# One side-masked copy for the third tree level, and a new order of rows, decisions and sorting, in an audio tower on eight cores

### Which function is being tuned?

```
def reference(x, ...):
    h = tok(x)                                  # (8, 750, 64) -> (8, 735, 64), taps of 16, real and imaginary weights
    h = h + attn(layernorm(h))                  # two tanh recurrences of 256 units, then a linear layer to 64
    h = h + ffn(layernorm(h))
    return h

def ffn(x):                                     # a tree of 8 levels, 255 nodes, 64 -> 64 in each
    current = jnp.zeros((T,), dtype=jnp.int32)
    for _ in range(DEPTH + 1):
        all_nodes.append(current)
        score = jnp.einsum('td,td->t', flat_x, w1s[current]) + b1s[current]
        all_logits.append(score)
        choice = ((jnp.sign(score) + 1.0) / 2.0).astype(jnp.int32)
        current = current * 2 + choice + 1
    path_weights = jax.nn.gelu(jnp.abs(logits), approximate=False)
    for i in range(DEPTH + 1):
        t_i = jnp.einsum('td,tdo->to', flat_x, w2s[nodes_i]) + b2s[nodes_i]
        out = out + t_i * path_weights[:, i][:, None]
    return out
```

### What was edited?

- The product of level three (`M1`) leaves the four masked copies. The rows are multiplied once more, with the bit of their side alone (`x_side`, from `sel_side`, the sum of the four copies' selectors), and three matmuls use it with one copy of the weights; the weights' three further copies are no longer written.
- Each chunk so has three masks (`MASKS`) in place of two: one more bit spread on TensorE, copy on ScalarE and product on VectorE.
- Rows and decisions: batch 1's statistics and batch 0's scores come a turn or less earlier; rows of batch 1 ahead of batch 2's; decisions are written for both sides by VectorE, with no subtraction in `choose_group`; the agreement of the passes is spread between; GpSimd makes the buckets of batches 1 and 2 in one go.
- Sorting: the cast of `slot` and `spread_slots` move behind the first placement and the first part of the sort; tile groups are found between the second chunk's placements; wide matmuls between go from 12, 4, 6 to 9, 4, 4, 6.

```diff
--- before.py
+++ after.py
@@ -73,7 +73,7 @@
 G_POSITIONS = UPPER + COPIES * LOWER
-UPPER_AT = [(2 + k // 2 - k % 2 * 2, 2 + k % 2 * 2) for k in range(COPIES)]
+UPPER_AT = [(COPIES + k // 2, 2 + k % 2 * 2) for k in range(COPIES)]
 WHOLE, PIECE = 16, 4
@@ -83,8 +83,9 @@
 N_BIAS_LOADS = 2 * 14
-FC_AT, TURNED_AT, SCORED_AT = (38, 43), (42, None), (44, None)
-ROWS_GAPS = (((39, 0), (39, 1), (40, 0), (40, 1), (41, 0), (41, 1)), ((44, 0), (44, 1), (45, 1)))
+FC_AT, TURNED_AT, SCORED_AT = (38, 43), (42, None), (43, None)
+ROWS_GAPS = (((39, 0), (39, 1), (40, 0), (40, 1), (41, 0), (41, 1)), ((43, 1), (44, 0), (44, 1)))
+WAYS_GAP = (44, 1)
 WSCALE = 256.0
@@ -97,10 +98,11 @@
 KEEPS = 2
+MASKS = 3
 WEIGHED = 3
 UNSORT_LAG = 2
 AWAKE_FIRST = (18, 10, 10, 2)
-AWAKE = (12, 4, 6)
+AWAKE = (9, 4, 4, 6)
@@ -276,6 +278,8 @@
         sel = sb("sel", [P, COPIES, SIDES, CH], F16)
+        sel_side = sb("sel_side", [P, SIDES, CH], F16)
+        x_side = sb("x_side", [P, 2, SLOTS], F16)
         xs = sb("xs", [P, 2, SLOTS], F16)
@@ -313,7 +317,7 @@
         p_sort = [pairs23, pairs01, pairs45]
-        p_keep = [pairs67, pairs23] + [pairs45] * (2 * CHUNKS - 2)
+        p_keep = [pairs67, pairs23, pairs67] + [pairs45] * (MASKS * (CHUNKS - 1))
         p_y = [pairs23, pairs01]
...
@@ -390,28 +394,25 @@
-        def choose_group(eng, link, s, batch, by):
+        def choose_group(eng, s, batch, by):
             js = places_of(batch)
-            link(eng.tensor_tensor(way_a[:, js, :, 0], ones_h[:, 0:1].unsqueeze(2).broadcast_to([P, 2, ABOVE]),
-                                   way_a[:, js, :, 1], ALU.subtract))
             eng.tensor_tensor(group[:, js, :].rearrange("p t (a b) -> p t a b", b=2),
                               way_a[:, js, 0, :].unsqueeze(3).broadcast_to([P, 2, 2, 2]), way_a[:, js, 1:, :],
                               ALU.mult).then_inc(s[f"group_by_{by}"], 1)
-        def choose_bucket(eng, link, s, batch, by):
-            js = places_of(batch)
-            at = slice(js.start * GROUPS, js.stop * GROUPS)
-            link(eng.tensor_tensor(way_g[:, at, :, 0], ones_h[:, 0:1].unsqueeze(2).broadcast_to([P, 2 * GROUPS, DECIDED]),
+        def choose_bucket(eng, link, s, js, by):
+            at, n = slice(js.start * GROUPS, js.stop * GROUPS), (js.stop - js.start) * GROUPS
+            link(eng.tensor_tensor(way_g[:, at, :, 0], ones_h[:, 0:1].unsqueeze(2).broadcast_to([P, n, DECIDED]),
                                    way_g[:, at, :, 1], ALU.subtract))
             link(eng.tensor_tensor(in_2[:, at, :], group[:, js, :].rearrange("p t g -> p (t g)").unsqueeze(2).broadcast_to(
-                [P, 2 * GROUPS, 2]), way_g[:, at, 0, :], ALU.mult))
+                [P, n, 2]), way_g[:, at, 0, :], ALU.mult))
             link(eng.tensor_tensor(in_4[:, at, :].rearrange("p t (a b) -> p t a b", b=2),
-                                   in_2[:, at, :].unsqueeze(3).broadcast_to([P, 2 * GROUPS, 2, 2]),
+                                   in_2[:, at, :].unsqueeze(3).broadcast_to([P, n, 2, 2]),
                                    way_g[:, at, 1:3, :], ALU.mult))
             link(eng.tensor_tensor(in_8[:, at, :].rearrange("p t (a b) -> p t a b", b=2),
-                                   in_4[:, at, :].unsqueeze(3).broadcast_to([P, 2 * GROUPS, 4, 2]),
+                                   in_4[:, at, :].unsqueeze(3).broadcast_to([P, n, 4, 2]),
                                    way_g[:, at, 3:, :], ALU.mult))
@@ -605,6 +606,9 @@
                                      base=-CH, pattern=[[-1, COPIES], [-COPIES, SIDES], [0, CH]], channel_multiplier=1))
+            setup(pool.tensor_tensor(sel_side[:, :, :], sel[:, 0, :, :], sel[:, 1, :, :], ALU.add))
+            for k in range(2, COPIES):
+                setup(pool.tensor_tensor(sel_side[:, :, :], sel_side[:, :, :], sel[:, k, :, :], ALU.add))
@@ -676,10 +680,13 @@
                 ways(batch)
-                choose_group(pool, link, s, batch, "pool")
-                choose_bucket(pool, link, s, batch, "pool")
+                choose_group(pool, s, batch, "pool")
+                pool.wait_ge(s["group_by_pool"], batch + 1)
+                if batch == 0:
+                    choose_bucket(pool, link, s, places_of(0), "pool")
+            ways(2)
             pool.wait_ge(s["group_by_dve"], 1)
-            choose_bucket(pool, link, s, 2, "pool")
+            choose_bucket(pool, link, s, slice(places_of(1).start, places_of(2).stop), "pool")
@@ -849,15 +856,7 @@
                     dve.wait_ge(s_w2h, n + 1)
-                    if n < PIECES - 1:
-                        low_part(at, PIECE).then_inc(s_w2p, 1)
-                    else:
-                        link(low_part(at, PIECE))
-                        both = w2_p[:, :, :, :].rearrange("p a (g n) c -> p a g n c", n=G_POSITIONS)
-                        for part in range(2):
-                            last = v.tensor_copy(both[:, part, :, 1:COPIES, :], both[:, part, :, 0:1, :].broadcast_to(
-                                [P, GROUPS, COPIES - 1, CH]))
-                        last.then_inc(s_w2p, 1)
+                    low_part(at, PIECE).then_inc(s_w2p, 1)
                 else:
@@ -904,6 +903,26 @@
                 last.then_inc(s["xt_ready"], 1)
+            def ways_above(s, batch):
+                dve.wait_ge(s["scores_done"], batch + 1)
+                scores = p_above[batch].rearrange("p (t n) -> p t n", n=ABOVE)
+                for side, op in enumerate((ALU.is_le, ALU.is_gt)):
+                    last = v.tensor_scalar(way_a[:, places_of(batch), :, side], scores, 0.0, None, op)
+                return last
+            def ways_under(s, batch):
+                js = places_of(batch)
+                v.tensor_scalar(way_g[:, js.start * GROUPS:js.stop * GROUPS, :, 1],
+                                p_sub[batch].rearrange("p (t n) -> p t n", n=DECIDED), 0.0, None,
+                                ALU.is_gt).then_inc(s["ways_ready"], 1)
+            def token_ways(s, batch):
+                ways_above(s, batch)
+                ways_under(s, batch)
@@ -915,7 +934,10 @@
                     if stage == 2:
-                        return row_variances(s, batch)
+                        row_variances(s, batch)
+                        if (turn, l) == WAYS_GAP:
+                            token_ways(s, 0)
+                        return
                     if stage == 3:
@@ -930,16 +952,6 @@
                 tree_piece()
-            def token_ways(s, batch):
-                dve.wait_ge(s["scores_done"], batch + 1)
-                js = places_of(batch)
-                v.tensor_scalar(way_a[:, js, :, 1], p_above[batch].rearrange("p (t n) -> p t n", n=ABOVE), 0.0, None,
-                                ALU.is_gt)
-                v.tensor_scalar(way_g[:, js.start * GROUPS:js.stop * GROUPS, :, 1],
-                                p_sub[batch].rearrange("p (t n) -> p t n", n=DECIDED), 0.0, None,
-                                ALU.is_gt).then_inc(s["ways_ready"], 1)
@@ -954,14 +966,18 @@
-            def agreement():
-                link(v.tensor_tensor(gap[:, :, :, :], h_e[:, :, 0, :, 0:SEG - 1], h_e[:, :, 1, :, 0:SEG - 1],
-                                     ALU.subtract))
-                link(v.tensor_tensor(gap[:, :, :, :], gap[:, :, :, :], gap[:, :, :, :], ALU.mult))
-                link(v.tensor_scalar(gap[:, :, :, :], gap[:, :, :, :], TOLERANCE ** 2, None, ALU.is_le))
-                v.tensor_reduce(agree[:, :], gap[:, :, :, :].rearrange("p l k j -> p (l k j)"), AX.X,
-                                ALU.add).then_inc(s_agree, 1)
+            def agreement(step):
+                if step == 0:
+                    link(v.tensor_tensor(gap[:, :, :, :], h_e[:, :, 0, :, 0:SEG - 1], h_e[:, :, 1, :, 0:SEG - 1],
+                                         ALU.subtract))
+                if step == 1:
+                    link(v.tensor_tensor(gap[:, :, :, :], gap[:, :, :, :], gap[:, :, :, :], ALU.mult))
+                if step == 2:
+                    link(v.tensor_scalar(gap[:, :, :, :], gap[:, :, :, :], TOLERANCE ** 2, None, ALU.is_le))
+                if step == 3:
+                    v.tensor_reduce(agree[:, :], gap[:, :, :, :].rearrange("p l k j -> p (l k j)"), AX.X,
+                                    ALU.add).then_inc(s_agree, 1)
@@ -977,7 +993,6 @@
                 link(v.tensor_reduce(slot[:, :], places[:, :, :], AX.X, ALU.add))
-                v.tensor_copy(slot_h[:, :], slot[:, :]).then_inc(s["slots_ready"], 1)
@@ -1007,10 +1022,15 @@
                     dve.wait_ge(s["xs_high_ready"], c + 1)
-                n = 2 * c + q
+                n, here = MASKS * c + q, slice(c * CSLOTS, (c + 1) * CSLOTS)
                 dve.wait_ge(s["keep_ready"], n + 1)
+                if q == MASKS - 1:
+                    v.tensor_tensor(x_side[:, :, here], xs[:, :, here],
+                                    keep[:, n % KEEPS, 0, :].unsqueeze(1).broadcast_to([P, 2, CSLOTS]),
```

(114 more changed lines are left out.)

### What does the profiler show before the change?

The page is one execution under the profiler, slowest core; times in us unless marked ns, Lnnn a source line. Parts: engine busy times, 40 slices in busy tenths (PEclk is TensorE's granted clock), DMA queues, the critical chain, the costliest instruction groups (busy, mean ns, idle before and its releaser), DMA issues.

```text
span 129.1 us, 5369 instructions; the slowest of 8 cores (126.4 to 129.1 us)
## 1 busy us (share of the span) xinstructions
PE 113.2 (88%) x2144; PEld 85.7 (66%) x2144; DVE 96.6 (75%) x304; ACT 51.6 (40%) x213; POOL 60.3 (47%) x183
## 2 busy tenths in 40 slices
PE   5999957897896999999979699999999999999830
PEld 2336825785895999998864345586668767877520
DVE  1569366995979988887868979894899299927650
ACT  0761725897474888877740203510310221010000
POOL 7346038998997000001105782003588468647810
PEclk9999999999779999999999958999999999999995
DMA  3876489295077343000000000000000000000002
GB/s 32 158 217 220 77 145 226 52 218 113 5 169 160 105 114 83 10 6 15 10 12 4 0 5 0 0 0 5 0 0 5 0 0 5 0 5 5 0 5 69
DMA packets 9447, 7.28 MB, mean 56 GB/s; under 512 B 4650, under 2 KB 8010, under 8 KB 9418
## 3 DMA queue, kind: packets, MB, share of 16 engines
q1 hardware_dynamic: 8332, 6.86, 23.3%
q10 hardware_dynamic: 1086, 0.04, 0.5%
HBM read 6.59 MB, written 0.20 MB: 53 GB/s over the span
## 4 chain that ended last, share of the span: by engine, by line
PE 48%; DVE 18%; DMA 13%; POOL 6%; ACT 5%; issue 4%; SPq 2%; DVEq 0%; POOLq 0%
PE pairs L1326 47%; DMA early<-weights_dram 7%; DMA w_f<-w_dram 5%; DVE h_lo L800 3%; POOL rs L601 2%; DVE w_f L1012 1%; DVE w_p L832 1%; ACT h_hi L1230 1%; DVE weighed L1026 1%; ACT w_hi L1209 1%; DVE xt L904 1%; DVE xp L785 1%; SPq L454 1%; POOL summed L699 1%; DVE xb L999 1%
## 5 line engine op out<-in xcount | busy, mean ns | idle before, releaser
L1326 PE MATMUL pairs<-h_hi,w_hi 128*128 128x49 f16 x492 | 34.2, 186 | 0.9 <-ACT h_hi L1230 0.6
L1326 PEld LDWEIGHTS pairs<-h_hi,w_hi 128*128 128x128 f16 x492 | 25.2, 97 | 2.3 <-ACT h_hi L1230 1.1
L1230 ACT ACTIVATE h_hi<-pairs 128x98 f16<-128x98 f32 x82 | 21.0, 257 | 13.3 <-PE pairs L1326 12.9
L1326 PE MATMUL pairs<-h_hi,w_lo 128*128 128x49 f16 x324 | 25.8, 186 | 0.2 <-issue 0.2
L1326 PE MATMUL pairs<-h_lo,w_hi 128*128 128x49 f16 x324 | 22.9, 187 | 2.8 <-DVE h_lo L800 2.4
L1326 PE MATMUL pairs<-ident_h 128*128 128x512 f16 (+1 forms) x64 | 18.2, 442 | 1.9 <-POOL ident_h L561 1.6
L1326 PEld LDWEIGHTS pairs<-h_lo,w_hi 128*128 128x128 f16 x324 | 17.2, 98 | 3.8 <-DVE h_lo L800 3.3
L1326 PE MATMUL pairs<-w_p,w_f 128*128 x144 | 18.9, 286 | 0.0
L1326 PEld LDWEIGHTS pairs<-h_hi,w_lo 128*128 128x128 f16 x324 | 18.6, 97 | 0.3 <-issue 0.3
L800 DVE TENSOR_TENSOR h_lo<-h_f,h_hi 128x98 f16<-128x98 f32 x52 | 15.1, 291 | 4.5 <-ACT h_f L1232 2.8
L1026 DVE TENSOR_TENSOR weighed<-pairs,coef 128x384 f32<-128x384 f32 x18 | 9.5, 550 | 8.7 <-POOL coef L442 6.7
(11 more groups left out here) (213 smaller groups left out, 238.9 us busy)
## 6 DMA issues: line engine op xcount, KB each, us to landing
w_f<-w_dram SPq DMA_DIRECT2D x4, 512.0 KB, 6.8
w_f<-w_dram SPq DMA_DIRECT2D x4, 256.0 KB, 4.8
early<-taps_dram SPq DMA_DIRECT2D x2, 256.0 KB, 5.7
early<-weights_dram SPq DMA_DIRECT2D x1, 512.0 KB, 9.6
w_f<-w_dram SPq DMA_DIRECT2D x4, 128.0 KB, 2.7
early<-weights_dram SPq DMA_DIRECT2D x1, 384.0 KB, 8.8
w2t_f<-w_top_dram SPq DMA_DIRECT2D x2, 192.0 KB, 4.5
w_f<-w_dram SPq DMA_DIRECT2D x6, 64.0 KB, 2.5
```

Source lines behind the costliest of these rows:

```text
L1230: a.activation(h_hi[l][:, :, to:to + SEG], z, ACT.Tanh, scale=1 / WSCALE).then_inc(hi_ready, 1)
L1326: return mm(z, w, x, start=start, stop=True, skip_group_check=True)
```

### What were the times without the change?

| what | before |
|---|---|
| median of 3 runs | 132.06 us (131.19 to 132.87) |
| the profiled execution's own time | 130.83 us |
| its span on the slowest core (1) | 129.1 us |
| spans of the eight cores | 126.4 to 129.1 us |
| mean granted TensorE clock, core 1; core 3 | 0.962; 0.995 |
| TensorE busy | 113.2 us (88%) |
| VectorE busy | 96.6 us (75%) |
| GpSimd busy | 60.3 us (47%) |
| ScalarE busy | 51.6 us (40%) |

### Did it help?

Run time went up by 0.97%.

The changed kernel took 132.35 us in the median against 131.43 us for the kernel before, 21 runs each. The ratio is 1.0097 with a 95% interval of 1.0071 to 1.0123: slower by about 1%, where 0.6 us faster was forecast. The ratio leaves out slow runs, in which half of the chip's cores ran longer at a lower clock or the time stood out by over 1.5%, so it isn't the quotient of the two medians, 1.0070.

A forecast was written before the change was run, and what follows sets the result against it. TensorE looked like the limit after the recurrence, its end passing to VectorE's and GpSimd's chain. Adding 1.6 us there, taking about 1.6 off ahead and up to 0.6 at the end gave some 0.6 us faster: 131.5 us (130.0 to 132.9).

The forecast's parts named there:

- TensorE's saving per slot tile: Level-three-to-five products after the recurrence: 0.99 us falls to 740 ns, 0.25 us less in each of nine tiles, 2.2 us.
- That the saving would not reach the end: Kernel's end: TensorE alone would gain about 1.7 us, but the end moves to VectorE's and GpSimd's chain.
- up to 0.6 us: Kernel's end: up to 0.6 us gained because TensorE no longer ends last.
- The cost of the third mask: VectorE's chain: about 0.55 us once before the first coefficients and once in each of two loops, 1.6 us added.
- About 1.6 us off ahead of the first coefficients: On VectorE's chain ahead of the first coefficients: earlier work and denser TensorE work take about 1.6 us off.
- the first part: Ahead of sorting: ranks start earlier without GpSimd's subtraction and with rows prepared earlier, 0.5 to 1 us off.
- this risk: Ahead of the ranks: the four added wide products may hold the last transposes a little; no size given.
- 0.59 us of GpSimd's group choice: Ahead of the ranks at 74.4 us: GpSimd's subtraction, 0.20 us plus its wait of 0.39 us, goes away.
- 0.3 to 0.5 us from half clock beside the ranks: Beside the ranks: denser TensorE work avoids half clock, 0.3 to 0.5 us more off.
- 0.2 us from the weights' copies: In the recurrence: copies of the level-three weights leave it, perhaps 0.2 us off.
- The strongest way to slower: VectorE's new mask runs beside GpSimd at 0.9 us, not 0.55, and added waits lose the early gain: 133.2 us.
- the 0.6 us: Whole kernel: the forecast's summed gain, some 0.6 us faster, 131.5 us.

### Why was the prediction wrong?

The main cause of the slower time is the third mask's multiplication on VectorE. It takes 0.47 to 0.51 us, and it runs three times on the chain that sets the end: once before the first path scores and once in each of the two loops from one set of coefficients to the next. Put into the kernel before, with its bit spread on TensorE, its copy on ScalarE and the narrower products but without the new order, it delayed the third chunk's path scores by 1.36 us and the output by 1.55 us, or by 1.23 to 1.27 us on the three cores that kept full clock. Taken out of the changed kernel with its spread and copy, with TensorE's shorter products left in, it gave 1.31 us back from the recurrence's end to the output (57.53 to 56.22 us, medians of eight cores). With the multiplication alone made twice, it cost 1.51 us more (59.04 us), and the kernel took 1.0232 times the time of before (1.0179 to 1.0285) where the change as it is took 1.0097 (1.0071 to 1.0123).

- **TensorE's saving per slot tile, forecast as 0.25 us: right.** The level-three-to-five products take 0.75 us where they took 0.99.
- **That the saving would not reach the end: right.** With the narrow products and no third mask (level three then left out for three of the four copies' tokens) the output came 56.22 us after the recurrence's end, with the wide products and no third mask 56.27 us. The forecast left it up to 0.6 us, though, because TensorE would no longer end last. That term was mis-sized, it is 0.05 us. Before the change VectorE's last sum, which waits for TensorE, ended only 0.63 us behind GpSimd's last (55.91 and 55.28 us after the recurrence's end). And when GpSimd ends last, two slot tiles are left for TensorE to add back in place of one: on most cores 1.04 us from GpSimd's last sum to the output, where 0.69 us came behind VectorE's. That leaves 0.28 us (55.91 + 0.69 less 55.28 + 1.04). GpSimd's last sum itself also came 0.20 us later with the narrow products than with the wide ones (55.15 against 54.95 us), both without the third mask; why stays open.
- **The cost of the third mask, forecast as 1.6 us: the mechanism was right, the size a little high.** The period between coefficient waits went from 12.40 to 12.82 us on the slowest cores with the same idle 2.27 us. With the new order the mask put the first, second and third scores off by 0.47, 0.92 and 1.37 us (45.56 against 44.19 us at the third), so each of its three places costs 0.45 to 0.47 us and not 0.55. At the output it was 1.31.
- **About 1.6 us off ahead of the first coefficients: this step failed, and it turned the sign.** The new order by itself brought 0.33 us (56.27 against 56.60 us), and the kernel with it alone took 0.9988 of the time of before (0.9948 to 1.0028). The parts that the forecast gave for it were 0.5 to 1 us, 0.3 to 0.5 us and 0.2 us, together 1.0 to 1.7, so 1.6 was already near the top. Of the first part, the last low rows did come 0.54 us earlier (3.81 us after the recurrence's end against 4.35), but their transposes did not come earlier at all (4.42 against 4.40), and the ranks only 0.29 us, gained behind the transposes. Four wide products, whose results nothing uses and which the change puts ahead of the last transposes, held these until 72.93 us on the slowest core, when their rows had been ready since 72.32. Without those four the ranks came a further 0.55 us earlier and the output 0.40 us (0.55 to 0.57 us on the three cores that kept full clock to the end). The forecast named this risk and gave it no number. It also counted 0.59 us of GpSimd's group choice as what the ranks waited for, but VectorE chose a group beside it and ended last, at 74.26 us against 74.22 on core 1. With 1.6 us from this step in place of 0.33, and all else as measured, the kernel would have been 0.34 us faster.
- **0.3 to 0.5 us from half clock beside the ranks, a part of the 1.6: mis-sized.** The trace of before has a granted clock of 0.50 from 75 to 78 us on core 1, and the forecast took it for the chip's. From the recurrence's end to chunk 0's sorting core 1 took 12.51 us, the median core 12.26, so half clock cost 0.25 us there, and on the other seven cores there was nothing to win. With the old order 3 of 16 profiled core executions had this loss, with the new order none of 48.
- **0.2 us from the weights' copies, which leave the recurrence, the last part of the 1.6: not seen.** The recurrence ended at 66.75 us in the median of the cores before and at 66.80 after, among cores that lie from 65.1 to 68.5 us. A saving of 0.2 us can't be told in that.

Put together, in us from the recurrence's end to the output: 0.33 gained by the order, 0.05 gained by TensorE's narrower products and 1.31 lost by the mask give 0.93 slower. That this is the difference of the two traces is no further check, since each of the three steps is the difference of two neighbours on the way from one kernel to the other. The strongest way to slower that the forecast named was a mask of 0.9 us together with a lost early gain, at 133.2 us. Most of the early gain was indeed lost; the mask did not take 0.9 us. The 133.2 also doesn't follow from the forecast's own terms: three masks of 0.9 us and no early gain, less the 0.6 us, give 134.2.

The forecast feared that the third mask, the side mask, would run at 0.9 us beside GpSimd. VectorE's larger mask, of 1536 elements, does slow down so. On the slowest core of the changed kernel, VectorE's timeline has the same operation twice:

```profile
105.70 1.75 DVE L1032 TENSOR_TENSOR early<-xs,keep 128x1536 f16<-128x1536 f16 x1
...
108.63 1.07 DVE L1032 TENSOR_TENSOR early<-xs,keep 128x1536 f16<-128x1536 f16 x1
```

and GpSimd's timeline has this beside them, and its cast alone:

```profile
105.54 1.10 POOL L702 TENSOR_TENSOR summed<-weighed 128x384 f32<-128x384 f32 x1 [1.14 <-DVE weighed L1046]
...
108.95 0.85 POOL L709 CAST ys<-summed 128x64 f16<-128x64 f32 x1
...
112.98 0.26 POOL L709 CAST ys<-summed 128x64 f16<-128x64 f32 x1
```

The first mask starts inside GpSimd's sum and takes 1.75 us; the second takes 1.07, and GpSimd's cast beside it takes 0.85 us in place of 0.26. The side mask comes right behind the second and was spared: 0.51 us from its start to the next operation in the loop, and 0.47 ahead of the loops. The Trainium skill, "SBUF — State Buffer", section "SBUF: two separate sides", says that VectorE and GpSimd share one pair of ports, which the one that starts first holds for its whole instruction when VectorE reads two inputs from SBUF and GpSimd reads SBUF too. These rows agree with that; no run here took GpSimd's work away to show it.

### What carries over to other kernels?

A saving on the busiest engine is worth what the chain behind it lets through: here 0.25 us in each of nine slot tiles came to 0.05 us, while an operation of 0.5 us on an engine whose loop had no idle time but the wait for its own round trip cost 0.45 to 0.47 us each time. Follow one period of each engine's loop, and ask of each idle stretch whom it waits for, before two engines' work is traded. For what comes ahead of a join, find the last arrival after the change and not before it, count what an in-order engine has queued in front of it, and take a dip of the clock seen on one core as one core's.

### What did the runs show of the hardware?

A short idle stretch of TensorE can cost clock right behind it, on some cores and not on others. In all kernels with the narrow products TensorE waits 2.4 to 2.7 us for GpSimd's last sum and then has 24 matmuls. Over five such kernels and eight cores each, 25 of 40 took 0.87 to 0.89 us for them, and 15 took longer, 0.94 to 1.46 us. In the two kernels with the wide products, where TensorE waits 1.15 to 1.20 us at this place, none of 24 core executions lost clock there: from these matmuls' start to the output they all took 1.23 to 1.28 us. With the side mask alone, TensorE's timeline on core 7:

```profile
124.60 1.46 PE L1335 MATMUL pairs<-ys,early 128*128 128x64 f16 x24 [2.43 <-POOL ys L709]
```

and on core 1:

```profile
123.56 0.87 PE L1335 MATMUL pairs<-ys,early 128*128 128x64 f16 x24 [2.42 <-POOL ys L709]
```

In core 7's windows (us, then busy us of TensorE, its weight loads, VectorE, ScalarE and GpSimd, granted clock, DMA share, GB/s) the clock is 1.00 while TensorE idles and 0.50 when it starts again:

```profile
123.00:124.20 1.20, 0.00 (x0) 0.00 (x0) 0.87 (x4) 0.00 (x0) 0.94 (x4) 1.00 0.00 0
...
124.60:125.60 1.00, 1.00 (x19) 1.00 (x20) 0.00 (x0) 0.00 (x0) 0.00 (x0) 0.50 0.00 0
```

0.50 is 1.2 GHz, and it costs 0.59 us at the very end of a kernel. Three of the eight cores had it with the mask alone, which is part of why the output came 1.55 us later there, when the third scores came 1.36 us later. No run changed the idle stretch and nothing else. The Trainium skill, "TensorE: Matmul & The Clock Gate", section "What's actually happening", says that an idle TensorE is taken back to 1.2 GHz. Core 7's rows agree with that; core 1, with the same idle stretch, kept 2.4 GHz, so the effect came on some cores only.
